# Six chained layers on eight cores: a shorter tie rule in the first expert layer, and another order of products, turns and banks in the second

## What was changed

In the first expert layer two VectorE operations that made the keys of the second-highest score (at least equal times a small rank, plus one where greater) become one (score minus second score, plus a rank of 2 to the power -120). In the second layer the up-products are made in five fills of 256 columns (the shared expert's 128), order 0, 1, 4, 2, 3, all ahead of the turns, in banks of their own; `g_t1` and `g_y` go to two banks outside the ring. SiLU comes per fill, the Tanh after the fourth and from the copied logits, its negated maximum from the first element of the sorted eight, so that a reduction goes. The shared expert's down-products come last, its turn just behind the third pair's products.

```diff
--- before.py
+++ after.py
@@ -176,8 +176,9 @@
               + ["f_hT", "f_log", "f_h0", "f_h1", "f_h2", "f_t0", "f_t1", "f_t2", "f_t3", "f_t4", "f_y"]
               + ["x_hT", "x_s0", "x_s1", "x_p0", "x_p1", "x_p2", "x_o0", "x_o1"]
               + ["e_hT", "e_qk", "e_value", "e_s0", "e_s1", "e_s2", "e_s3", "e_p0", "e_v", "e_p1", "e_p2", "e_o", "e_oT", "e_zT", "e_wo", "e_ff"]
-              + ["g_hT", "g_log", "g_h0", "g_h2", "g_h1", "g_t0", "g_t1", "g_t2", "g_t3", "g_t4", "g_y"])
+              + ["g_hT", "g_log", "g_h0", "g_h1", "g_h4", "g_h2", "g_h3", "g_t0", "g_t1", "g_t2", "g_t3", "g_t4", "g_y"])
 TAIL_NUMBER = {name: n for n, name in enumerate(TAIL_FILLS)}
+LAST_BANKS = {"g_t1": 6, "g_y": 5}
 LN_A, LN_F, LN_C, LN_E, LN_Z, LN_Z2, LN_G = range(7)
 DEFERRED = (LN_F, LN_C, LN_E)
 
@@ -365,7 +366,7 @@
         x_ready = sem("cross_attention_added")
         tail_full = sem("tail_full")
 
-        signalled = ["a_q", "a_k", "a_s0", "a_s1", "a_s2", "a_s3", "a_o", "f_log", "g_log", "x_s0", "x_s1", "e_s0", "e_s1", "e_s2", "e_s3"] + [f"{w}{i}" for w in ("f_h", "g_h") for i in range(4)]
+        signalled = ["a_q", "a_k", "a_s0", "a_s1", "a_s2", "a_s3", "a_o", "f_log", "x_s0", "x_s1", "e_s0", "e_s1", "e_s2", "e_s3"] + [f"{w}{i}" for w in ("f_h", "g_h") for i in range(5)]
         read = {name: sem(f"{name}_read") for name in TAIL_FILLS if name not in signalled}
         a_mask = sem("a_queries_masked")
         a_soft = sem("a_softplus_ready")
@@ -386,7 +387,8 @@
         g_max, g_tanh, g_silu, g_u, g_shared = sem("g_half_negmax"), sem("g_tanh"), sem("g_silu"), sem("g_silu_gated"), sem("g_shared_silu_scaled")
         x_done = sem("x_finished")
 
-        freed = {"a_o": (a_out, 1), "f_log": (f_exp, 1), "g_log": (g_tanh, 1), "g_h2": (g_silu, 3), "g_h0": (g_silu, 2), "g_h1": (g_silu, 5)}
+        freed = {"a_o": (a_out, 1), "f_log": (f_exp, 1), "g_h0": (g_silu, 1), "g_h1": (g_silu, 2),
+                 "g_h4": (g_silu, 3), "g_h2": (g_silu, 4), "g_h3": (g_silu, 5)}
         for i in range(4):
             freed.update({f"a_s{i}": (a_soft, i + 1), "a_q": (a_mask, 1), "a_k": (a_keys, 1)})
             freed.update({f"e_s{i}": (e_att, i + 1)})
@@ -464,6 +466,8 @@
 
             if name in ATTENTION_BANK:
                 return ATTENTION_BANK[name]
+            if name in LAST_BANKS:
+                return LAST_BANKS[name]
             return (TAIL_NUMBER[name] - TAIL_NUMBER["a_proj"] + ATTENTION_BANK["a_proj"]) % TB
 
         def bank(name):
@@ -795,7 +799,7 @@
             def start(name):
 
                 earlier = [m for m in TAIL_FILLS[:TAIL_NUMBER[name]] if bank_number(m) == bank_number(name)]
-                if name not in FIRST_IN_BANK:
+                if name not in FIRST_IN_BANK and name not in LAST_BANKS:
                     before = earlier[-1]
                     pe.wait_ge(*(freed[before] if before in freed else (read[before], 1)))
                 return bank(name)
@@ -1026,15 +1030,19 @@
             full(mm(start("g_log")[:, 0:E], hT, router1))
             tl_wait_done(pe, setup_fill("w1T", 4))
             tl_wait_done(pe, setup_fill("w2T", 4))
-            for i in (0, 2, 1):
-                tl = start(f"g_h{i}")
+
+            def expert_pair(n):
+                tl = start(f"g_h{n}")
                 for half in range(2):
-                    if i == 2:
+                    if n == E // 2:
                         last = mm(tl[R * half:R * half + R, 0:P], hT[:, 0:R], w1T[:, 2 * E + half, :])
                     else:
-                        c = 512 * (2 * i + half)
-                        last = mm(tl[R * half:R * half + R, :], hT[:, 0:R], w1q[:, c:c + 512])
+                        c = 512 * (2 * (n // 2) + half) + 256 * (n % 2)
+                        last = mm(tl[R * half:R * half + R, 0:256], hT[:, 0:R], w1q[:, c:c + 256])
                 full(last)
+
+            for n in (0, 1, 4, 2, 3):
+                expert_pair(n)
 
             def turned_back(n):
                 tl = start(f"g_t{n}")
@@ -1048,7 +1056,7 @@
                 for c in range(2):
                     for half in range(2):
                         e, o = 4 * (n // 2) + n % 2 + 2 * half, 256 * n + P * c + R * half
-                        last = mm(total[R * half:R * half + R, 0:P], W2[:, o:o + R], w2T[:, 2 * e + c, :], n == 0 and c == 0, n == 3 and c == 1)
+                        last = mm(total[R * half:R * half + R, 0:P], W2[:, o:o + R], w2T[:, 2 * e + c, :], n == 0 and c == 0, False)
                 return last
 
             turned_back(0)
@@ -1058,13 +1066,14 @@
             turned_back(2)
             pair_out(1)
             turned_back(3)
+            pair_out(2)
             turned_back(4)
-            pair_out(2)
+            pair_out(3)
             pe.wait_ge(read["g_t4"], 1)
             for c in range(2):
                 o = 256 * 4 + R * c
-                mm(total[R * c:R * c + R, 0:P], W2[:, o:o + R], w2T[:, 2 * E + c, :], False, False)
-            full(pair_out(3))
+                last = mm(total[R * c:R * c + R, 0:P], W2[:, o:o + R], w2T[:, 2 * E + c, :], False, True)
+            full(last)
 
         @block.scalar
         def _(act):
@@ -1297,12 +1306,12 @@
             act.copy(hT[:, 0:R], filled(act, "e_zT")[:, 0:R]).then_inc(read["e_zT"], 1)
             silu_set()
             turn(12, 15)
-            tl = filled(act, "g_log")
-            act.wait_ge(g_max, 1)
-            act.activation(sc8[:, 1, :], tl[:, 0:E], ACT.Tanh, bias=st[:, 0:1], scale=0.5).then_inc(g_tanh, 1)
-            for name, c, m in (("g_h0", 0, 256), ("g_h0", 256, 256), ("g_h2", 1024, P), ("g_h1", 512, 256), ("g_h1", 768, 256)):
-                tl = filled(act, name)
-                act.activation(W0[:, c:c + m], tl[:, c % 512:c % 512 + m], ACT.Silu).then_inc(g_silu, 1)
+            for n in (0, 1, 4, 2, 3):
+                m = 256 if n < E // 2 else P
+                act.activation(W0[:, 256 * n:256 * n + m], filled(act, f"g_h{n}")[:, 0:m], ACT.Silu).then_inc(g_silu, 1)
+                if n == 2:
+                    act.wait_ge(g_max, 1)
+                    act.activation(sc8[:, 1, :], sc8[:, 2, :], ACT.Tanh, bias=st[:, 0:1]).then_inc(g_tanh, 1)
             for n in (1, 2, 4):
                 m = 256 if n < E // 2 else P
                 act.copy(W2[:, 256 * n:256 * n + m], filled(act, f"g_t{n}")[:, 0:m]).then_inc(read[f"g_t{n}"], 1)
@@ -1584,8 +1593,7 @@
             dve.wait_ge(c_bias, 1)
             link(dve.scalar_tensor_tensor(sc8[:, 3, :], ebias[:, :], st[:, 1:2], sc8[:, 1, :], ALU.mult, ALU.add))
             link(dve.max(sc8[:, 4, :], sc8[:, 3, :]))
-            link(dve.scalar_tensor_tensor(sc8[:, 5, :], sc8[:, 3, :], sc8[:, 4, 1:2], earlier_by_pair[:, :], ALU.is_ge, ALU.mult))
-            link(dve.scalar_tensor_tensor(sc8[:, 5, :], sc8[:, 3, :], sc8[:, 4, 1:2], sc8[:, 5, :], ALU.is_gt, ALU.add))
+            link(dve.scalar_tensor_tensor(sc8[:, 5, :], sc8[:, 3, :], sc8[:, 4, 1:2], earlier_by_pair[:, :], ALU.subtract, ALU.add))
             link(dve.max(sc8[:, 2, :], sc8[:, 5, :]))
             dve.wait_ge(f_score, 1)
             link(dve.scalar_tensor_tensor(sc8[:, 4, :], sc8[:, 5, :], sc8[:, 2, 1:2], sc8[:, 0, :], ALU.is_ge, ALU.mult))
@@ -1703,15 +1711,14 @@
             tl = filled(dve, "g_hT")
             done(dve.tensor_scalar(hT.rearrange("p (c q) -> p c q", c=2), tl[:, 0:R].unsqueeze(1).to_broadcast([P, 2, R]), cols[:, 4:5], cols[:, 5:6], ALU.mult, ALU.add), "g_hT")
             tl = filled(dve, "g_log")
-            link(dve.tensor_scalar(sc8[:, 2, :], tl[:, 0:E], 0.5, None, ALU.mult))
-            dve.tensor_reduce(st[:, 0:1], sc8[:, 2, :], AX.X, ALU.max, negate=True).then_inc(g_max, 1)
+            done(dve.tensor_scalar(sc8[:, 2, :], tl[:, 0:E], 0.5, None, ALU.mult), "g_log")
             link(dve.max(sc8[:, 4, :], sc8[:, 2, :]))
             link(dve.scalar_tensor_tensor(sc8[:, 5, :], sc8[:, 2, :], sc8[:, 4, 0:1], earlier_first[:, :], ALU.is_equal, ALU.mult))
-            link(dve.max(sc8[:, 4, :], sc8[:, 5, :]))
+            link(dve.max(sc8[:, 0, :], sc8[:, 5, :]))
             for half in range(2):
                 rows = slice(R * half, R * half + R)
                 keys = sc8[rows, 5, :].rearrange("p (a b c) -> p a b c", a=2, b=2)[:, :, half, :]
-                ins = dve.tensor_scalar(sc8[rows, 3, 0:E // 2].rearrange("p (a c) -> p a c", a=2), keys, sc8[rows, 4, 0:1], None, ALU.is_equal)
+                ins = dve.tensor_scalar(sc8[rows, 3, 0:E // 2].rearrange("p (a c) -> p a c", a=2), keys, sc8[rows, 0, 0:1], None, ALU.is_equal)
             link(ins)
 
             def gated(n):
@@ -1722,6 +1729,7 @@
 
             gated(0)
             gated(1)
+            dve.tensor_scalar(st[:, 0:1], sc8[:, 4, 0:1], -1.0, None, ALU.mult).then_inc(g_max, 1)
             copy_out("g_t0", W2[:, 0:256], bank("g_t0")[:, 0:256])
             gated(2)
             gated(3)
@@ -1861,8 +1869,8 @@
     con[p, P + R + p // 8 % HG] = np.float32(8 ** -0.5)
     con[p[0:R], P + R + HG + p[0:R] // 32] = 1.0
```

(4 more changed lines are left out.)

## The computation

```python
# first expert layer: top 2 of 8 experts (softmax of x @ router_w plus a bias picks them), SwiGLU experts
_, sel = jax.lax.top_k(scores + expert_bias[None, :], K)
...
# second expert layer, _L1_ffn_ref; x is (4, 128, 128), EXPERT_DIM 256, 8 experts and one shared
h = (x - mu) / jnp.sqrt(var + LN_EPS) * ln_gamma + ln_beta
shared_out = jax.nn.silu(jnp.einsum('btd,fd->btf', h, sw1)) @ sw2.T
probs = jax.nn.softmax(h @ router_w.T, axis=-1)
top_prob = jnp.max(probs, axis=-1)
top_idx = jnp.argmax(probs, axis=-1)
h1 = jax.nn.silu(jnp.einsum('btd,efd->ebtf', h, ew1))
eo = jnp.einsum('ebtf,edf->ebtd', h1, ew2)
gate = jax.nn.one_hot(top_idx, N_EXPERTS, dtype=h.dtype) * top_prob[..., None]
return shared_out + jnp.einsum('ebtd,bte->btd', eo, gate)
...
x = x + _L0_xattn_ref(ctx_1024, _layernorm(x), mask_BxS2_bk0, ...)
x = x + _L0_attn_ref(_layernorm(x), ...)
x = x + _L0_ffn_ref(_layernorm(x), ...)
x = x + _L1_xattn_ref(_layernorm(x), ctx_1024)
x = x + _L1_attn_ref(_layernorm(x), ...)
x = x + _L1_ffn_ref(_layernorm(x), ...)
```

## Baseline

| | us |
|---|---|
| median of 3 runs | 214.61 |
| lowest, highest | 213.7, 215.07 |
| the profiled execution's own time | 213.85 |
| its span (slowest core, core 3) | 212.1 |
| spans of the eight cores | 211.0 to 212.1 |
| PE, DVE, ACT, POOL busy | 200.6, 165.9, 148.5, 66.8 |

### Profiler output for the unedited kernel

How to read it: one execution, slowest core, us unless ns; L and a number is a source line. 1 busy time by engine, 2 the same in 40 slices (tenths; PEclk the granted TensorE clock), 3 DMA queues, 4 the chain that set the end, 5 groups by cost and what they waited for, 6 DMA issues and landing times.

```text
span 212.1 us, 3896 instructions; the slowest of 8 cores (211.0 to 212.1 us)
## 1 busy us (share of the span) xinstructions
PE 200.6 (95%) x1307; PEld 149.7 (71%) x1307; DVE 165.9 (78%) x452; ACT 148.5 (70%) x282; POOL 66.8 (31%) x90
## 2 busy tenths in 40 slices
PE   7989988999999999999999999999999999898993
PEld 2567677688888888888888888888865464675542
DVE  3499959748899789899889899989875456787572
ACT  3448647986689969999879889889726184346540
POOL 3244993299840075620166520000001111100300
PEclk9999999999999999999999999999999999999999
DMA  2999994100000000000067000000040000000000
GB/s 58 262 276 130 267 300 164 43 2 0 0 3 0 0 2 3 0 2 0 0 183 241 0 2 0 5 0 0 0 114 0 0 5 0 0 3 3 0 0 6
DMA packets 7090, 10.99 MB, mean 52 GB/s; under 512 B 768, under 2 KB 4512, under 8 KB 6944
## 3 DMA queue, kind: packets, MB, share of 16 engines
q1 hardware_dynamic: 6640, 10.38, 18.1%
q10 hardware_dynamic: 432, 0.38, 0.7%
HBM read 10.72 MB, written 0.03 MB: 51 GB/s over the span
## 4 chain that ended last, share of the span: by engine, by line
PE 78%; DVE 8%; ACT 5%; DMA 4%; issue 2%; POOL 1%; SPq 0%; POOLq 0%; DVEq 0%; ACTq 0%
PE ps_s L528 26%; PE ps_o L528 24%; PE mx L528 19%; PE setup L528 5%; DMA xf<-in_ctx 4%; DVE stats L1369 2%; ACT wvo L1097 1%; ACT prob L1149 1%; ACT L1174 1%; DVE mv L1375 1%; DVE Ql L1426 1%; DVE xf L1383 1%; POOL lrs L1848 1%; ACT arena L1272 0%; DVE junk L1433 0%
## 5 line engine op out<-in xcount | busy, mean ns | idle before, releaser
L1149 ACT ACTIVATE prob<-ps_s,maskb 128x512 f32<-128x512 f32 x68 | 46.9, 689 | 5.9 <-PE ps_s L528 5.0
L1155 ACT CAST probh<-prob 128x512 fp32r<-128x512 f32 x68 | 42.2, 621 | 9.9 <-PE ps_o L528 7.8
L1433 DVE CUSTOM_DVE_ANT_0 junk<-mx,maskrow 128x512 bf16<-128x512 f32 x64 | 41.8, 688 | 7.4 <-PE mx L528 7.2
L454 POOL TENSOR_TENSOR probl<-prob,probh 128x512 fp32r<-128x512 f32 x25 | 32.2, 1293 | 23.2 <-ACT probh L1155 23.2
L454 DVE TENSOR_TENSOR probl<-prob,probh 128x512 fp32r<-128x512 f32 x42 | 31.2, 746 | 2.6 <-ACT probh L1155 2.3
L528 PE MATMUL ps_s<-Ql,xTh 128*128 128x512 f32 x68 | 27.4, 403 | 0.6 <-ACT prob L1149 0.4
L528 PE MATMUL mx<-xTh,Qh 128*128 128x512 f32 (+1 forms) x80 | 26.5, 392 | 0.4 <-DVE mxs L1433 0.3
L528 PE MATMUL ps_s<-Qh,xTl 128*128 128x512 f32 x68 | 26.8, 394 | 0.0
L528 PE MATMUL ps_s<-Qh,xTh 128*128 128x512 f32 x68 | 26.8, 394 | 0.0
L528 PE MATMUL ps_o<-probl,xh 128*128 128x512 f32 x63 | 25.5, 405 | 0.0
L528 PE MATMUL ps_o<-probh,xl 128*128 128x512 f32 x63 | 24.7, 392 | 0.0
(11 more groups left out here) (358 smaller groups left out, 353.3 us busy)
## 6 DMA issues: line engine op xcount, KB each, us to landing
w2q<-in_w SPq DMA_DIRECT2D x1, 1152.0 KB, 15.7
xf<-in_ctx SPq DMA_DIRECT2D x2, 512.0 KB, 8.5
xf<-in_ctxT SPq DMA_DIRECT2D x1, 1024.0 KB, 6.3
wkT<-in_ctx SPq DMA_DIRECT2D x1, 1024.0 KB, 8.0
wsq<-in_squares SPq DMA_DIRECT2D x1, 652.0 KB, 9.9
prob<-in_swiglu_out SPq DMA_DIRECT2D x1, 576.0 KB, 4.3
arena<-in_Wkv SPq DMA_DIRECT2D x1, 512.0 KB, 12.9
arena<-in_Wout SPq DMA_DIRECT2D x1, 512.0 KB, 13.4
```

The costliest lines, as they stand in the source:

```text
L454: eng.tensor_tensor(probl[:, n % 3, :], prob[:, n % 3, :], probh[:, n % 3, :].bitcast(F32), ALU.subtract).then_inc(s_pl[low_engine(n)], 1)
L1149: act.activation(prob[:, n % 3, :], ps_s[n % 2][:, :], ACT.Exp, bias=maskb[:, i:i + 1]).then_inc(s_exp, 1)
L1155: act.copy(probh[:, n % 3, :], prob[:, n % 3, :]).then_inc(s_ph, 1)
L1433: mx_done(dve.tensor_tensor_reduce(junk[:, MX_NUMBER[step] % MXB, :], mx[:, :], maskrow[:, 512 * c:512 * c + 512], 1.0, -3.0e38, ALU.add, ...
```

## Forecast, written ahead of the run

The prediction took one dependent chain at the kernel's end as the bound, with TensorE at full granted clock. Terms 0 - 0.08 + 0.15, about +0.1 us on 214.61, gave 214.7 us, range 213.7 to 215.5.

## Timing with the edit

New time over old: 1.0048, so close to no change.

| | before | after |
|---|---|---|
| median of 22 runs each, us | 214.41 | 215.34 |
| lowest to highest, us | 213.33 to 216.42 | 213.98 to 216.96 |
| ratio, 95% interval | | 1.0048, 1.0025 to 1.0071 |
| profiled execution's span, slowest core, us | 212.1 | 212.7 |

The account below looks back on a forecast made before the run.

Parts of the forecast that it names:

- The sum: Whole kernel: 0 for the first layer, -0.08 us and +0.15 us for the second layer's start and end, about +0.1 us.
- The first expert layer: Router: one VectorE operation fewer, its 0.2 to 0.3 us falling into the gated product's 0.39 us wait for SiLU; counted 0.
- The start of the second layer: Up-products to first turn: 256-column pieces end when 512-column ones did; only the dropped maximum shortens the chain, about -0.08 us.
- the dropped maximum: VectorE's router chain in the second layer: a 0.16 us operation removed, half overlapped, giving about -0.08 us.
- the way to a faster kernel that the prediction named: Second layer: turns up to 0.3 us earlier as gates miss late SiLUs, end hides last copy; about 214.2 us.
- The later Tanh: Second layer: it has slack, since the shared gate is wanted later too; no cost counted.
- The end of the second layer: Last products: shared products wait for the fifth turn's copy, last product ends near 209.05 against 208.87, about +0.15 us.

## Looking back

### Why the prediction was right on the verdict and wrong on the size

The forecast was 214.7 us, within 1%; measured were 215.34 against 214.41, ratio 1.0048 (1.0025 to 1.0071). The verdict and range held. The sum said +0.1 us and the chip +1.0 (0.5 to 1.5). That 215.34 still lies under the range's upper end of 215.5 us is owed to the width of the range, and so to luck: it covered a cost that the sum had no term for.

**Main cause.** Two things add up. The first is shown: the order of the last products. The shared expert's turn stands alone behind the third pair's products, which adds one change on TensorE from products on a 128x64 tile to a turn on a 128x128 tile and back, and the shared expert's products stand last. With that order alone in the kernel before, the tail (from the transpose of the last `hT` to the issue of the store) grew from 8.52 to 8.82 us; the rest of the change gave 0.09 back, so it is 8.73, +0.21. The second makes up most of the rest, and is shown in part: TensorE's program grew by fourteen instructions (sixteen matmuls and weight loads more, two waits fewer), so that an eleventh 16 KB block of its code was asked for at the very end: in the profiled execution just behind the store's issue on two cores, after the last recorded instruction on two more, ahead of the store on three, on one not at all. With sixteen further instructions at the start of the changed kernel, which moved that fetch to at least 1.7 us ahead of the store on every core, the tail was still 8.73 us but the ratio was 1.0005 (0.9967 to 1.0042), and the time less the slowest core's span fell from 2.18 us to 1.85 (before: 1.80).

**How far the second part is shown.** That a block of code fetched just behind the store's issue delays the store is shown: in the profiled executions of all kernels, ten cores had the block 0.10 to 0.61 us behind it, and their issue-to-end was 2.57 to 3.09 us; on all others it was 2.27 to 2.32. It also happened in the kernel before with nothing but fourteen or twelve more TensorE instructions.

That moving the block takes the surplus away was seen twice. The intervals of the ratios overlap, but most of their width comes from executions whose slowest core had a lower clock. Where the slowest core was at full clock, the changed kernel took 214.83 us (9 executions), with the sixteen further instructions 213.90 (7), the kernel before 213.67 (34): the first two are 0.93 us apart (0.4 to 1.4), and what is left over the kernel before, 0.23, is about the 0.21 of the tail. The changed kernel was not timed again in the round of that experiment, but one round has the second case: with the shared turn back beside the fourth the time less span was over 1.90 us in 8 of 12 executions, with a throwaway turn added, which also moved the block ahead of the store on all cores, in 0 of 12.

That it is a still later block, 3.3 to 4.1 us behind the store's issue, which lengthens the time outside the span is not shown. Just the two kernels with such blocks had executions over 2.0 us there, but no trace caught such a block in an execution with a long time outside the span, and the kernel before with fourteen more instructions, which has as many TensorE instructions as the changed one, had neither: its time less span stayed at 1.81 us, its ratio at 1.0010 (0.9971 to 1.0049). Another effect of adding instructions is not ruled out for this part. As for sizes, in those executions at full clock the slowest core's span grew by 0.51 us (0.21 of it the tail, the rest about the 0.26 by which the delayed stores lengthened it in the kernel before with fourteen more instructions) and the time outside the span by 0.65.

**The first expert layer (right in the zero, only partly in its reason).** It was said that the removed VectorE operation goes into the wait for SiLU. With that part alone in the kernel before, the tail and the mean core span stayed as they were (211.32 us both). But the wait for SiLU grew only from 0.39 to 0.45 us; the rest of the 0.2 to 0.3 went into a new wait of 0.25 us for GpSimd's scaled score, one operation earlier, which the prediction didn't have.

**The start of the second layer (right in sum, not in the step).** It was said that 256-column products end when the 512-column ones did, and that the dropped maximum gives 0.08 us. The gate did begin 0.06 us earlier, but the first turn stayed (3.27 against 3.28 us after the `hT` transpose; it began 0.55 us after the gate's start, before 0.50, and why is open). So the way to a faster kernel that the prediction named, turns up to 0.3 us earlier, did not open either. The 0.08 came one step later: the first down-product started 0.48 us after the start of the copy it reads, before 0.57. The sum `g_y` now has a bank apart from the first turn's and one wait less; that this is the reason was not tested. The later Tanh had slack, as was said: the shared expert's gate ended at 206.79 us, its turn began at 207.67.

**The end of the second layer (the step that failed).** It was said that the shared products would wait for ScalarE's copy of the fifth turn, +0.15 us. They did not: the twelve last matmuls took 0.88 us in one stream, and the copy was over at 208.31, just as its reader came up. The term was too small as well: by the prediction's own times (last product ending at 209.05 against 208.87) it was 0.18 rather than 0.15, and the trace has 0.30, from the start of the fourth turn to the end of the last product 2.09 us where it was 1.79. What cost was mainly the switch: a throwaway turn that nobody reads, put between the third and fourth pairs' products in a kernel whose shared turn was early, lengthened the tail by 0.30 us, though it is one matmul of 128 columns. Moving the change's own turn back beside the fourth gave 0.19 of the end's cost back (tail 8.73 to 8.54 us); the other 0.11 is that with the shared products last the fourth pair's products meet the copy of their own turn, a wait that the lone turn hides. The profile before held the sign of the switch, weight loads idle for 0.17 us ahead of each turn that followed down-products, and the sum left it out. The Trainium skill, page "TensorEngine Tiling (Array Packing)", section "Key Properties", says that changing the tiling mode drains TensorE, and the trace agrees: that 0.17 us gap stands at each change from the 128x64 tiles of the down-products to a 128x128 turn.

**What the sum had no term for.** Code fetch. The profile before listed ten blocks on queue q8, and the diff adds fourteen instructions to one engine. The Trainium skill, page "Runtime: NRT & Kernel Launch", section "Instruction fetch mechanics", says that code is refilled in 16 KiB blocks of 256 instructions and that crossing a boundary is mostly hidden. The runs agree on the block (16 KB each, 10 against 11). They agree that it is hidden when it comes 0.49 us or more ahead of the store, and differ when it comes at the store, where it cost that core 0.3 to 0.8 us.

### What to carry to other kernels

On TensorE, count the changes between tile shapes as well as the columns: an extra lone turn (128x128 tile) between products on 128x64 tiles cost 0.30 us here, and moving one back beside its neighbour gave 0.19, so keep turns side by side, as the fourth and fifth were. When a change alters an engine's instruction count (its separate waits count too), compare the number and the moment of its code blocks near the final store; a few throwaway instructions early in the program can move a block away from it. And when two kernels differ by less than 1%, measure the part that changed on every core (the tail agreed to 0.02 us) before reading a reason into medians of executions that scatter by 3 us, and compare like with like: executions whose slowest core was at full clock scattered by 1.6 us in the kernel before.

### What the runs showed of the hardware that was not expected

- A 16 KB code block that began 0.10 to 0.61 us behind the issue of a 32 KB store stretched the time from issue to the end of the span from 2.3 to as much as 3.09 us (ten cores of ten).
- One 128-column turn on a 128x128 tile, put between products on 128x64 tiles, cost 0.30 us of the chain, where a 128-column matmul in their stream took 0.055.
- Whether TensorE's last block was fetched, and when, differed from core to core in one execution of one program: in the changed kernel from 1.10 us ahead of the store's issue to 3.36 us behind it, and on core 2 not at all.
- A few instructions more or fewer on TensorE went with it: with 2,742 in the trace no core fetched the eleventh block, with 2,754 or 2,756 it differed from core to core, with 2,758 it came ahead of the store on all.
- In the kernel before, executions whose slowest core had a mean granted clock near 0.992 took 0.9 us more than those at full clock, near 0.983 1.9 us more.
